# Expert blocks: fewer filler transfers, waits of the accumulating stores by expert, GpSimd's loop unrolled

### What does this kernel compute?

```python
gate = softmax(x @ W_gate + b_gate)
top_g, top_i = top_k(gate, 2)
combine = sum(one_hot(top_i, 8) * top_g[..., None], axis=2)
expert_out = einsum('bsd,edf->bsef', x, W_experts) + b_experts
moe_out = einsum('bsef,bse->bsf', expert_out, combine)
return attn_out + moe_out
```

### Which lines change?

One: all padding slots are written by 16 indirect transfers ahead of the records (2 tiles of 128 tokens times 8 experts), instead of 16 for each half batch (256). Two: VectorE works out, for each block, how many earlier stores must have landed: all of them at an expert's last block and at the first block of the next, otherwise all but the last three. SyncE counts the landed stores in order (m_done), and each of the four result buffers has a semaphore of its own. Three: GpSimd's loop over blocks is unrolled, so row numbers are read straight from the list, with no copy of them first.

```diff
+ is_end, alone = row[:, 0:NB], row[:, NB:2 * NB - 1]
+ then(dve.tensor_tensor(big, kk..., ends..., ALU.is_equal))
+ then(dve.tensor_reduce(is_end, big, AX.X, ALU.max))
+ then(dve.tensor_tensor(alone, is_end[:, 0:NB - 1], is_end[:, 1:NB], ALU.max))
+ then(dve.tensor_scalar(alone, alone, 3.0, -3.0, ALU.mult, ALU.add))
+ then(dve.tensor_tensor(alone, alone, kk[:, 0:NB - 1], ALU.add))
+ then(dve.tensor_scalar(order[:, 0:NB - 1], alone, 1.0, None, ALU.max))
...
- sp.wait_ge(q["m_added"], 16 * NB)
+ for i in range(NB):
+     sp.wait_ge(q[f"m_added{i % 4}"], 16 * (i // 4 + 1))
+     sp.sem_inc(q["m_done"], 1)
...
- for k in range(2):  
-     ...
-     for e in range(NE):
-         pool.indirect_dma_start(out=slot_dram, ...)
+ def place_fillers():
+     for k in range(NF):       # NF = 2
+         for e in range(NE):
+             pool.indirect_dma_start(out=slot_dram, ...)
...
- def fetch(i, n, k):
-     await_ge(pool, f"m_rows{k}", n * 16)
-     pool.sem_inc(q["pool_went_on"], 1)
-     pool.tensor_copy(idx[:, k:k + 1], lst[:, bass.ds(i, 1), 0].bitcast(U32)).then_inc(q["m_idx"], 1)
-     pool.wait_ge(q["m_idx"], i + 1)
-     await_ge(pool, "m_tr", i - 3)
-     ...
+ def fetch(i):
+     if i >= 4:
+         pool.wait_ge(q["m_tr"], i - 3)
+     pool.indirect_dma_start(out=rows[i % 4], out_offset=None, in_=h2_dram,
+                             in_offset=bass.IndirectOffsetOnAxis(ap=lst[:, i, 0:1].bitcast(U32), axis=0)).then_inc(q[f"m_rows{i % 4}"], 16)
- def add(i, k):
-     await_ge(pool, "m_added", 16 * (i - 3))
-     pool.sem_inc(q["pool_went_on"], 1)
-     pool.tensor_copy(idx[:, 4 + k:5 + k], lst[:, bass.ds(i, 1), 0].bitcast(U32)).then_inc(q["m_to"], 1)
-     pool.wait_ge(q["m_to"], i + 1)
-     pool.wait_ge(q["m_y"], i + 1)
-     await_ge(pool, "m_added", 16 * i)
-     ...
+ def add(i):
+     if i == NB - 1:
+         pool.wait_ge(q["m_done"], i)
+     elif i:
+         pool.wait_ge(q["m_done"], pool.value_load(order[0:1, i:i + 1], min_val=1, max_val=NB))
+         pool.sem_inc(q["pool_went_on"], 1)
+     pool.wait_ge(q["m_y"], i + 1)
+     pool.indirect_dma_start(out=out_rows, out_offset=bass.IndirectOffsetOnAxis(ap=lst[:, i, 0:1].bitcast(U32), axis=0),
+                             in_=ysb[i % 4], in_offset=None, compute_op=ALU.add).then_inc(q[f"m_added{i % 4}"], 16)
...
- with pool.Fori(1, NB // 4 - 1) as n:
-     blocks(n, "middle")
+ for i in range(NB):
+     if i + 4 < NB:
+         fetch(i + 4)
+     add(i)
...
- await_ge(dve, "m_added", 16 * (i - 3))   # before the result buffer is written again
+ await_ge(dve, "m_done", i - 3)
```

More of the change, by code:

```diff
@@ L163, in program @@
         bexp = sbias[:, 6 * NT + 2 * NB:6 * NT + 3 * NB].bitcast(U32)
-        zrec = sbias[:, 6 * NT + 3 * NB:6 * NT + 3 * NB + 2 * NT].rearrange("p (t c) -> p t c", c=2)
-        assert 8 * NT + 3 * NB <= B * W
+        order = sbias[:, 6 * NT + 3 * NB:6 * NT + 4 * NB].bitcast(U32)
+        assert 6 * NT + 4 * NB <= B * W
         tok = sb("token_numbers", [P, NT])
@@ L171, in program @@
         recs = sb("records", [P, 4, 3])
-        zrecs = sb("filler_records", [P, 2, 2])
-        zslots = sb("filler_slots", [P, 2, NE], U32)
-        idx = sb("row_numbers", [P, 8], U32)
+        NF = 2
+        zrecs = sb("filler_records", [P, NF, 2])
+        zslots = sb("filler_slots", [P, NF, NE], U32)
         EW = 2 * C * D
@@ L192, in program @@
         sp_went_on pool_went_on made_count made_own route r_gate r_pref r_zero r_zeroed r_tokens r_copied r_scat0 r_scat1 r_scat2 r_scat3
-        in_list in_be ew_moved in_ew0 in_ew1 in_ew2 in_ew3 in_ew4 in_ew5 in_ew6 in_ew7 m_early_hi m_ehi m_elo m_idx m_rows0 m_rows1
-        m_rows2 m_rows3 m_tr m_hi m_hT m_full m_sum m_y m_added m_to z_copied z_scat0 z_scat1 f_att_out x1_out0 x1_out1 x1_out2 x1_out3
+        in_list in_be ew_moved in_ew0 in_ew1 in_ew2 in_ew3 in_ew4 in_ew5 in_ew6 in_ew7 m_early_hi m_ehi m_elo m_rows0 m_rows1
+        m_rows2 m_rows3 m_tr m_hi m_hT m_full m_sum m_y m_added0 m_added1 m_added2 m_added3 m_done z_scat0 z_scat1 f_att_out x1_out0 x1_out1 x1_out2 x1_out3
         h2_out0 h2_out1""".split()
@@ L401, in read_list @@
                     sp.wait_ge(q[f"r_scat{k}"], 16 * NT // 2)
-                for k in range(2):
-                    sp.wait_ge(q[f"z_scat{k}"], 16 * NE * NT // 2)
+                for k in range(NF):
+                    sp.wait_ge(q[f"z_scat{k}"], 16 * NE)
                 sp.dma_start(lst, slot_dram.rearrange("(i p) c -> p i c", p=P)).then_inc(q["in_list"], 16)
@@ L478, in _ @@
             pool.iota(rec[:, :, :, 1].bitcast(I32), pattern=[[0, 2], [P, NT]], base=0, channel_multiplier=1).then_inc(q["r_tokens"], 1)
-            pool.iota(zrec[:, :, 0].bitcast(I32), pattern=[[P, NT]], base=0, channel_multiplier=1).then_inc(q["r_tokens"], 1)
+            pool.iota(zrecs[:, :, 0].bitcast(I32), pattern=[[P, NF]], base=0, channel_multiplier=1).then_inc(q["r_tokens"], 1)
             pool.wait_ge(q["r_tokens"], 2)
@@ L492, in place @@
                                             in_=recs[:, k, 1:3], in_offset=None).then_inc(q[f"r_scat{k}"], 16)
-                for k in range(2):
-                    await_ge(pool, f"z_scat{k}", m * 16 * NE)
-                    pool.sem_inc(q["pool_went_on"], 1)
-                    pool.tensor_copy(zrecs[:, k:k + 1, :], zrec[:, bass.ds(2 * m + k, 1), :]).then_inc(q["z_copied"], 1)
-                    pool.tensor_copy(zslots[:, k:k + 1, :], glog[:, bass.ds(2 * m + k, 1), :].bitcast(U32)).then_inc(q["z_copied"], 1)
-                    pool.wait_ge(q["z_copied"], 4 * m + 2 * k + 2)
-                    pool.sem_inc(q["pool_went_on"], 1)
+            def place_fillers():
+                for k in range(NF):
                     for e in range(NE):
@@ L513, in attended @@
                 pool.dma_start(out_b[b][:, :, h * (D // 2):(h + 1) * (D // 2)], tmp, accum_op=ALU.add).then_inc(q["f_att_out"], 16)
+            place_fillers()
             place(0, 0)
@@ L536, in _ @@
             pool.wait_ge(q["f_t_full"], B * NH * T)
-            def fetch(i, n, k):
-                await_ge(pool, f"m_rows{k}", n * 16)
-                pool.sem_inc(q["pool_went_on"], 1)
-                pool.tensor_copy(idx[:, k:k + 1], lst[:, bass.ds(i, 1), 0].bitcast(U32)).then_inc(q["m_idx"], 1)
-                pool.wait_ge(q["m_idx"], i + 1)
-                await_ge(pool, "m_tr", i - 3)
-                pool.sem_inc(q["pool_went_on"], 1)
-                pool.indirect_dma_start(out=rows[k], out_offset=None, in_=h2_dram,
-                                        in_offset=bass.IndirectOffsetOnAxis(ap=idx[:, k:k + 1], axis=0)).then_inc(q[f"m_rows{k}"], 16)
@@ L550, in add @@
-            def add(i, k):
-                await_ge(pool, "m_added", 16 * (i - 3))
-                pool.sem_inc(q["pool_went_on"], 1)
-                pool.tensor_copy(idx[:, 4 + k:5 + k], lst[:, bass.ds(i, 1), 0].bitcast(U32)).then_inc(q["m_to"], 1)
-                pool.wait_ge(q["m_to"], i + 1)
-                pool.wait_ge(q["m_y"], i + 1)
-                await_ge(pool, "m_added", 16 * i)
-                pool.sem_inc(q["pool_went_on"], 1)
-                pool.indirect_dma_start(out=out_rows, out_offset=bass.IndirectOffsetOnAxis(ap=idx[:, 4 + k:5 + k], axis=0),
-                                        in_=ysb[k], in_offset=None, compute_op=ALU.add).then_inc(q["m_added"], 16)
@@ L569, in _ @@
             for i in range(4):
-                fetch(i, 0, i)
+                fetch(i)
             attended(B - 1, 1)
             pool.wait_ge(q["f_att_out"], 16 * 2 * B)
-            blocks(0, "first")
-            with pool.Fori(1, NB // 4 - 1) as n:
-                blocks(n, "middle")
-            blocks(NB // 4 - 1, "last")
+            for i in range(NB):
+                if i + 4 < NB:
+                    fetch(i + 4)
+                add(i)
         @block.scalar
@@ L1293, in _ @@
             small = [row[:, 7 * NT + NE * i:7 * NT + NE * (i + 1)] for i in range(4)]
-            count, limit = row[:, 3 * NT + NE:3 * NT + 2 * NE], row[:, 3 * NT + 2 * NE:3 * NT + 3 * NE]
+            count, limit, full_part = (row[:, 3 * NT + NE * i:3 * NT + NE * (i + 1)] for i in (1, 2, 3))
             run, blk, start, base = (t_in, t_lg)[(NT - 1).bit_length() % 2], small[0], small[1 + NE.bit_length() % 2], small[3]
+            ends = small[2 - NE.bit_length() % 2]
             def running(now, other, n):
@@ L1317, in first_blocks @@
                 then(dve.tensor_copy(small[1], blk))
-                ends, free = running(small[1], small[2], NE)
-                assert free is start
+                now, free = running(small[1], small[2], NE)
+                assert now is ends and free is start
                 then(dve.tensor_tensor(start, ends, blk, ALU.subtract))
@@ L1337, in block_experts @@
                 then(dve.tensor_scalar(bexp, row[:, 0:NB], -1.0, None, ALU.add))
+                is_end, alone = row[:, 0:NB], row[:, NB:2 * NB - 1]
```

(30 more changed lines are left out.)

### What did one profiled run look like?

How to read it: one execution, slowest core, us unless ns; L and a number is a source line. 1 busy time by engine, 2 the same in 40 slices (tenths; PEclk the granted TensorE clock), 3 DMA queues, 4 the chain that set the end, 5 groups by cost and what they waited for, 6 DMA issues and landing times.

```text
span 1898.7 us, 26720 instructions
## 1 busy us (share of the span) xinstructions
PE 1535.2 (81%) x7004; PEld 1055.0 (56%) x7005; DVE 975.5 (51%) x2065; ACT 916.1 (48%) x1842; POOL 656.0 (35%) x1039
## 2 busy tenths in 40 slices
PE   5989999968597789778977887779777777777774
PEld 5868888856264455444544555445432555555553
DVE  4457677658375566555755565556574422222221
ACT  3123333334386577667856676668675322222221
POOL 0012222212613432244224422442243355555553
PEclk9999999978798899889988998899876889889887
DMA  4032222454233334043323341333255555554554
GB/s 121 1 117 88 90 83 88 148 168 113 51 64 85 70 68 116 18 99 83 78 75 64 78 106 31 86 84 77 64 142 112 130 96 90 90 96 90 90 91 68
DMA packets 104492, 166.58 MB, mean 88 GB/s; under 512 B 33020, under 2 KB 41340, under 8 KB 103140
## 3 DMA queue, kind: packets, MB, share of 16 engines
q1 hardware_dynamic: 64992, 113.69, 21.5%
q0 software_dynamic: 34816, 46.37, 14.8%
q10 hardware_dynamic: 4611, 5.74, 1.1%
HBM read 62.71 MB, written 52.83 MB: 61 GB/s over the span
## 4 chain that ended last, share of the span: by engine, by line
PE 47%; DMA 21%; issue 10%; another core or an unknown queue 8%; ACT 7%; DVE 6%; ACTq 0%; POOLq 0%; POOL 0%; DVEq 0%; SPq 0%
DMA out_dram<-plain,row_numbers 18%; PE banks L206 9%; PE banks L208 8%; PE banks L207 8%; PE banks L993 6%; PE banks L956 5%; PE banks L976 4%; ACT banks L701 3%; ACT plain L711 2%; DVE plain L1386 2%; DMA h_rows<-plain 1%; DMA plain<-in_L_ffn_b_experts_dram 1%; PE banks L965 1%; PE banks L869 1%
## 5 line engine op out<-in xcount | busy, mean ns | idle before, releaser
L206 PE MATMUL banks<-parts 128*128 128x512 f32 (+4 forms) x1096 | 475.7, 434 | 74.3 <-issue 27.3
L207 PE MATMUL banks<-parts 128*128 128x512 f32 (+4 forms) x1096 | 456.1, 416 | 0.0
L208 PE MATMUL banks<-parts 128*128 128x512 f32 (+4 forms) x1096 | 452.7, 413 | 0.0
L1386 DVE TENSOR_REDUCE plain<-banks 128x1 f32<-128x512 f32 x512 | 334.7, 685 | 177.4 <-PE banks L956 88.4
L701 ACT ACTIVATE banks<-banks,plain 128x512 f32<-128x512 f32 x512 | 339.0, 662 | 67.5 <-DVE plain L1386 52.3
L711 ACT ACTIVATE plain<-banks 128x1024 f32<-128x1024 f32 x256 | 262.2, 1024 | 193.4 <-remote 118.7
L206 PEld LDWEIGHTS banks<-parts 128*128 128x128 f32 (+1 forms) x1096 | 227.1, 207 | 141.2 <-issue 61.2
L501 POOL DMA_INDIRECT slot_list<-filler_records,filler_slots x256 | 252.9, 988 | 97.8 <-issue 84.9
L208 PEld LDWEIGHTS banks<-parts 128*128 128x128 f32 (+1 forms) x1096 | 226.8, 207 | 50.7
L207 PEld LDWEIGHTS banks<-parts 128*128 128x128 f32 (+1 forms) x1096 | 227.5, 208 | 42.9
L976 PE MATMUL banks<-parts 104*128 104x512 f32 x512 | 188.9, 453 | 75.9 <-ACT plain L711 40.4
(11 more groups left out here) (175 smaller groups left out, 1787.2 us busy)
## 6 DMA issues: line engine op xcount, KB each, us to landing
parts<-parts SPq DMA_DIRECT2D x384, 128.0 KB
plain<-in_x_dram SPq DMA_DIRECT2D x32, 256.0 KB, 2.6
out_dram<-plain SPq DMA_DIRECT2D x32, 256.0 KB, 2.0
h_rows<-plain SPq DMA_DIRECT2D x32, 256.0 KB, 2.0
parts<-h_rows SPq DMA_DIRECT2D x8, 1024.0 KB, 4.5
parts<-plain SPq DMA_DIRECT2D x8, 1024.0 KB, 4.6
out_dram<-plain POOLq DMA_DIRECT2D x16, 512.0 KB
slot_list<-filler_records,filler_slots POOLq DMA_INDIRECT x256
```

The source lines that it names most:

```text
L206: pe.matmul(out, stat[0], mov[0], start=first, stop=False)
L207: pe.matmul(out, stat[0], mov[1], start=False, stop=False)
L208: return pe.matmul(out, stat[1], mov[0], start=False, stop=last)
L1386: dve.tensor_reduce(nmx[:, k, t:t + 1], bank[SB[t]][:], AX.X, ALU.max, negate=True).then_inc(q["f_max"], 1)
```

### What were the times without the change?

| What | Before |
|---|---|
| time, median of 3 runs | 1685.97 us |
| span of the profiled execution | 1898.7 us |
| TensorE / VectorE / ScalarE / GpSimd busy | 81% / 51% / 48% / 35% |
| chain that ended last: TensorE, transfers, issue | 47%, 21%, 10% |
| of it the accumulating stores (out_dram) | 18% |
| filler transfers (line 501), 256 | 252.9 us busy on GpSimd |
| accumulating stores (line 559), 72 | 1486.1 us (first) to 1892.3 us (last start) |
| granted clock of TensorE, mean of the span | 0.887 of full speed |

### What happened to the run time?

Faster: a run takes 7.8% less time than it did.

The kernel takes 1557.19 us (1549.53 to 1560.48, 4 runs) against 1686.32 us for the kernel before (4 runs): the ratio is 0.9225, 95% interval 0.9206 to 0.9244, so 129 us less.

A forecast was written before the change was run, and what follows sets the result against it. Store landings bounded the expert blocks at 5.7 us each; TensorE would then set 4.6 us. 72 blocks save 79 us, fewer fillers 5 us: 1686 - 84 = 1602 us, range 1568 to 1640 us.

The forecast's parts named there:

- the landing of the store set the pace of the blocks: Expert blocks: a store takes 4.78 us to land, about 0.8 us follows, and the next store starts 5.62 us after.
- weakest step: Expert blocks: assumed to last about as long unprofiled as profiled, since their chain is transfers, not record-heavy work.
- fewer fillers were to bring 5 us: Beside attention: 240 filler transfers disappear where GpSimd mostly waits for VectorE; 5 us counted for less traffic.
- the pace behind the landing, 4.6 us a block: Expert blocks, landing out of most cycles: 4.6 us in place of 5.7 us a block, saving 79 us over 72 blocks.
- TensorE's 4.1 us busy time and 0.4 us of issue per block: Expert blocks: TensorE busy 72.4 us in 100 us, 4.1 us of each 5.7 us block, plus 0.4 us of issue.
- TensorE sets the pace: Expert blocks after the change: TensorE's busy time and issue, with 0.1 us for full waits, give 4.6 us a block.
- the full waits at 0.1 us a block: Expert blocks: some 16 stores still wait for all earlier ones, counted at 0.1 us a block.
- the ring of four result buffers: Expert blocks: the four result buffers should absorb the rest of the 16 full waits, beyond 0.1 us a block.
- GpSimd's cycle: Expert blocks: two transfers of 1.6 and 1.0 us, about 0.6 us of issue beside each, a register load: some 4 us.
- The path to slower: Expert blocks: one queue serves stores in turn, 6.0 us a block, 18 us more, near 1704 us; slower given 0.05.

### Why was the prediction right in its direction and too small?

**Main cause.** The 129 us came all but entirely from the 72 expert blocks, and only two parts of the change together brought them. Before, a cycle of 5.72 us per block was set by the landing of the accumulating store (4.8 us and some 0.8 us behind it). Right beneath it lay a second limit. With the landing out of the way but the loop kept, GpSimd's own cycle of two copies, register offsets, two indirect transfers and the register load of the new waits took 5.50 us. With the waits by expert alone, the loop and the copies left in place, the kernel took 1676.04 us in place of 1688.02; with the loop unrolled and the copies gone but all waits kept, 1687.84 us; with both, 1557.19 us in place of 1686.32. Lifting either limit leaves the other; lifting both left 3.2 us a block where no store waits for all ahead of it (TensorE 3.19 to 3.21 us, GpSimd 3.17 us) and 3.88 us on average. Of the second limit the copies with their waits are the larger half: unrolled but with the copies kept, the kernel took 0.9706 of the time before, against 0.9932 with loop and copies and 0.9225 with neither. The change itself brings part of this limit: some 0.7 us of the 5.50 are the new register load, so the cycle of GpSimd in the kernel before is, by estimate from these rows, some 4.8 us; no run measured it.

**Right: the landing of the store set the pace of the blocks, and it left most of the chain.** The prediction read it as the cycle's limit; with every store made to wait for all ahead of it again, by other numbers in the list of waits alone, stores stood 5.77 us apart and all of the gain was gone. Landings made 82.9% of the chain of the blocks before and 37.0% after, 71 of them and 21.

**Right: the time of the blocks could be read from the profiled execution.** The prediction called this its weakest step, because that execution was 213 us longer than the timed runs. The stores' stretch shrank by 131 us in the profiles (406.2 to 275.4 us) and the timed runs by 129 us. With the kernel before given only the 16 fillers, stores stood 5.72 us apart in a profiled execution of ordinary length (1684.5 us), and the first came at 1272.4 us, against 1275.9 us after the whole change: attention took as long. What made the attention part of that one profiled execution longer is not known. Profiling as such does not, since that kernel's profiled execution is as long as its timed runs; the fillers alone do not, since with all 256 of them put back into the kernel after the profiled execution spanned 1555.9 us.

**Right that it is little, half the size: fewer fillers were to bring 5 us.** With this part alone the ratio was 0.9985 (0.9974 to 0.9995), about 2.6 us. Putting the 256 transfers back into the kernel after made it 1558.9 us, inside the spread of its runs. They occupied an engine that was waiting for VectorE anyway: GpSimd's attention stores waited 513.8 us for VectorE without them and 192.4 us with them.

**Wrong: the pace behind the landing, 4.6 us a block; it was 3.88.** This term made the saving 79 us instead of 129. It was added up from TensorE's 4.1 us busy time and 0.4 us of issue per block, read from the stretch before, and 0.1 us for the full waits. The first two, 4.5 us, were too much: where no full wait (a store waiting for all ahead of it) is near, a block took 3.2 us. The third was too little: most of the other 0.7 us of the 3.88 belongs to the full waits, as worked out below. The two errors partly cancelled, so the pace came out nearer than its terms were. That TensorE sets the pace holds in part only: its matmuls and transposes make 23% of the chain of the blocks after. Two things made the 4.5 us too much.

- The busy time held more than work. At a granted clock of 0.90 a block kept TensorE busy 4.1 us; at 0.96 it was 3.32 us (239.06 us over 72). About half of the difference is matmuls at half speed, which came behind waits. Some stand at the pair of full waits of the kernel after (start us, us, engine, line, operation; idle before it in brackets):

```profile
1403.97 0.39 PE L208 MATMUL banks<-parts 128*128 x1
1405.88 0.66 PE L1045 MATMUL banks<-ident,plain 128*128 128x128 f32 x4 [1.52 <-DMA plain<-h_rows,score_bias]
1406.97 0.49 PE L206 MATMUL banks<-parts 128*128 x1 [0.43 <-issue]
...
1408.06 0.63 PE L207 MATMUL banks<-parts 128*128 x1
1408.48 0.63 PE L208 MATMUL banks<-parts 128*128 x1
...
1411.73 0.66 PE L1045 MATMUL banks<-ident,plain 128*128 128x128 f32 x4 [0.16 <-DMA plain<-h_rows,score_bias]
```

  TensorE stood still for 1.52 us and again for 0.43 us; soon after, matmuls start 0.42 us apart (1408.06 to 1408.48) in place of 0.23 us, the lower of its two levels, 1.2 in place of 2.4 GHz. The Trainium skill, "TensorE: Matmul & The Clock Gate", Part 1, says that a monitor sets the clock by how busy TensorE has just been; the trace agrees: the granted clock over the blocks was 0.87 to 0.88 in the three kernels with a landing per store, and 0.96 here. Before the change most blocks had such stops. TensorE's waits (engine, line, waited for: us in total, times, longest us), the first two before, 1500 to 1880 us, the others after, 1300 to 1540 us:

```profile
PE banks L1056 <- DMA plain<-h_rows,row_numbers: 72.6, 49, 2.6
PE banks L206 <- issue: 26.0, 62, 0.5
PE banks L1045 <- DMA plain<-h_rows,score_bias: 19.4, 14, 2.2
PE banks L206 <- issue: 7.1, 17, 0.6
```

  In the first stretch 158 matmuls start 0.40 to 0.44 us behind the one before, in the second 18; at 0.19 us more than the usual 0.23 us each, that is 0.45 and 0.05 us a block. The rest of the difference is at the edges of the stops and is counted as busy: four transposes take 0.66 us where TensorE stops behind them (1405.88) and hand over after 0.44 us where it does not, and the last matmul ahead of a stop counts 0.39 us (1403.97). Taking the stops out gave both back.
- The issue ahead of a block's first product fell with them, from 26.0 us over 66 or so blocks to 7.1 us over 63: 0.1 us a block instead of 0.4.

Seen from TensorE, 3.32 us of work, 0.1 us of issue and 0.3 us of waiting for rows (19.4 us over 63 blocks) make 3.7 of the 3.88 us; the rest is the two ends of the stretch.

**Wrong: the full waits at 0.1 us a block, the rest absorbed by the ring of four result buffers.** The result buffers did little harm: VectorE waited 7.3 us in all for SyncE's count. What the prediction left out is that GpSimd issues in order: a held store holds the fetch behind it. At a pair of full waits the stores stood until 1399.70 and 1405.55 us, so the fetches behind them went out at 1401.59 and 1407.43 us. The rows of the first were there when TensorE had stood 1.52 us for them (until 1405.88), those of the second after 0.16 us, behind matmuls at half speed. The landing waits in 63 blocks held GpSimd 41.3 us, and TensorE's 19.4 us of missing rows and the half-speed stretches behind them are what is left of them. With all waits kept, the 54 further full waits (71 less 17 that held GpSimd here) cost 131 us, 2.4 us each. By estimate the 17 that stayed cost as much each, 41 us or 0.6 us a block, in place of 0.1.

**Too high, and more important than it was made: GpSimd's cycle.** The prediction put it at some 4 us and below TensorE's 4.6. Measured it is 3.17 us, hardly below TensorE's 3.2, and behind a full wait the stores follow each other at this pace. What it would be with the new waits but with the loop or the copies still there was never worked out: 5.50 us with loop and copies, 4.67 us unrolled with copies. Counted so, the forecast would have said that two of the three parts of the change need each other.

**The path to slower did not show.** It had stores under way together served one after another, 6.0 us a block and near 1704 us. By its own terms 72 x 0.3 is 21.6 us and not 18, so near 1708 us; and the 0.2 us for SyncE's count were read from no row (0.02 us with all waits kept). Stores were 3.17 us apart with a landing of 5.1 us (4.6 to 5.6), so two were under way together, and a landing took only 0.3 us longer than before (4.8 us, 4.5 to 5.1).

### What carries over to other kernels?

When a wait is lifted from a chain, add up the next engine's own cycle instruction by instruction, with the issue gaps and waits between them and with what the change adds to it, before the saving is counted: here a limit of 5.50 us lay under one of 5.72. A busy time from a stretch in which TensorE keeps stopping is not its work: count the matmuls at the spacing seen at the higher clock level (here 12 at 0.23 us and four transposes in 0.44 us, 3.2 us a block), or the gain comes out too small. And price the waits that stay by all that stands behind them in the same engine's order, here the next fetch. Where independent accumulating stores can be told apart by data, wait only where rows can repeat: the Trainium skill, "DMA: Bandwidth & Descriptors", section "Two DMAs through the same engine are not ordered", says that only the completion semaphore orders two transfers, so the remaining waits must stay. No run here shows what happens without them.

### What did the runs show of the hardware?

Issue weighed as much as work on GpSimd: in the loop the two transfers and two copies make 3.0 us of a cycle of 5.50 us on its chain. A copy of one number per partition takes 0.20 us beyond the transfer ahead of it, yet two copies per block, the waits for them and the register load that then stands behind one of them lengthened the cycle from 3.17 to 4.67 us, and the loop with its register offsets to 5.50 us. A register load from on-chip memory and a wait against it ahead of each store add nothing that can be seen where nothing holds GpSimd's sequencer back (0.30 us ahead of the store, as ahead of the fetch); where a copy's result is waited for first, as in the loop, the load (0.30 and 0.15 us) and the issue behind it (0.58 us) stand on the chain. And an accumulating store cares little for another one under way: in the median 5.1 us to landing in the kernel after, where stores are 3.17 us apart between full waits, and 4.8 us alone.
